# Attention over 64 head-blocks, then a routed FFN: all probability blocks turned through DRAM, and P·V one step later

**Profile.** One profiled execution on the slowest core, in us unless ns is written; L12 is line 12 of the kernel. 1 busy time (PEld: TensorE's weight loads), 2 busy tenths in 40 slices (PEclk: granted clock), 3 DMA queues, 4 the chain that ended last, 5 costly groups with the idle time before them and its releaser, 6 DMA issues.

```text
span 826.0 us, 12667 instructions
## 1 busy us (share of the span) xinstructions
PE 819.4 (99%) x4198; PEld 698.1 (85%) x4198; DVE 591.0 (72%) x982; ACT 386.7 (47%) x957; POOL 264.5 (32%) x239
## 2 busy tenths in 40 slices
PE   9999999999999999999999999999999999999998
PEld 7888888888888888888888888888888888888997
DVE  6865835845857787777777777767776777688873
ACT  5643633542552355845444544454445444473221
POOL 0000000000000002955555555555555555352221
PEclk9999999999999999999999999999999999999999
DMA  8446546748976446476766666667656655750331
GB/s 307 182 153 207 171 153 212 214 153 183 225 262 190 145 159 232 142 234 187 208 204 185 183 209 204 179 192 210 205 168 203 208 169 173 236 191 1 80 113 64
DMA packets 126464, 150.67 MB, mean 182 GB/s; under 512 B 13120, under 2 KB 80576, under 8 KB 126144
## 3 DMA queue, kind: packets, MB, share of 16 engines
q1 hardware_dynamic: 126400, 149.87, 59.3%
HBM read 97.91 MB, written 51.91 MB: 181 GB/s over the span
## 4 chain that ended last, share of the span: by engine, by line
PE 98%; DMA 1%; issue 0%; SPq 0%; ACT 0%; DVEq 0%; DVE 0%
PE ps L1324 18%; PE ps L1326 18%; PE ps L1325 18%; PE ps L1466 7%; PE ps L1468 7%; PE ps L1467 7%; PE ps L1432 7%; PE ps L1377 7%; PE ps L1517 1%; PE ps L1516 1%; PE ps L1515 1%; PE ps L1562 1%; PE ps L1561 1%; PE ps L1560 1%; PE ps L1335 1%; PE ps L1333 1%
## 5 line engine op out<-in xcount | busy, mean ns | idle before, releaser
L639 ACT ACTIVATE part<-ps 128x512 f32<-128x512 f32 x138 | 82.6, 598 | 294.7 <-PE ps L1326 294.7
L545 POOL TENSOR_TENSOR probs<-probs,row_scale 128x512 f32<-128x512 f32 x64 | 67.5, 1055 | 183.0 <-DVE row_scale L1160 182.8
L545 POOL TENSOR_TENSOR bias_mask<-room,mask_neg 128x512 f32<-128x512 f32 x64 | 74.3, 1162 | 123.1 <-DMA room<-bias 123.1
L1466 PE MATMUL ps<-wo_hi,at_hi 128*128 128x512 f32 x256 | 102.4, 400 | 0.0
L790 ACT ACTIVATE probs<-probs,neg_max 128x128 f32<-128x128 f32 x256 | 99.1, 391 | 3.2 <-DVE neg_max L1143 3.1
L1468 PE MATMUL ps<-wo_hi,at_lo 128*128 128x512 f32 x256 | 100.2, 391 | 0.0
L1467 PE MATMUL ps<-wo_lo,at_hi 128*128 128x512 f32 x256 | 99.6, 389 | 0.0
L1102 DVE TENSOR_TENSOR resid<-ps,resid 128x512 f32<-128x512 f32 x128 | 84.9, 684 | 18.5 <-PE ps L1468 18.4
L1324 PE MATMUL ps<-wide_hi,kw_hi 128*128 128x512 f32 x224 | 96.5, 431 | 0.0
L1326 PE MATMUL ps<-wide_hi,kw_lo 128*128 128x512 f32 x224 | 87.9, 392 | 0.0
L1325 PE MATMUL ps<-wide_lo,kw_hi 128*128 128x512 f32 x224 | 87.5, 391 | 0.0
(11 more groups left out here) (137 smaller groups left out, 1697.5 us busy)
## 6 DMA issues: line engine op xcount, KB each, us to landing
k_room<-stage SPq DMA_DIRECT2D x64, 256.0 KB, 2.2
v_room<-stage SPq DMA_DIRECT2D x64, 256.0 KB, 2.6
room<-k_room SPq DMA_DIRECT2D x64, 256.0 KB, 2.9
room<-v_room SPq DMA_DIRECT2D x64, 256.0 KB, 3.4
turn_room<-blocks_t SPq DMA_DIRECT2D x248, 64.0 KB, 1.8
probs_t<-turn_room SPq DMA_DIRECT2D x62, 256.0 KB, 3.9
kraw<-wqk SPq DMA_DIRECT2D x30, 512.0 KB, 5.0
room<-wv SPq DMA_DIRECT2D x16, 512.0 KB, 5.9
```

The source lines that it names most:

```text
L545: return nc.gpsimd.tensor_tensor(o, a, b, op)
L639: return nc.scalar.activation(o, i, ACT.Copy)
L1466: pe.matmul(ps_o[i][:, :], ah, wh, start=(h == 0), stop=False)
```

**Old kernel.**

| | us |
|---|---|
| median of 3 runs | 826.65 |
| profiled execution, device time | 827.87 |
| its span | 826.0 |
| TensorE busy | 819.4 (99%) |
| VectorE busy | 591.0 (72%) |
| ScalarE busy | 386.7 (47%) |
| GpSimd busy | 264.5 (32%) |
| share of TensorE in the chain that ended last | 98% |
| TensorE in the 10 us from 740 to 750 (last steps) | 10.00 |
| VectorE in the same 10 us | 8.81 |
| VectorE, 600 to 740, of 140 us | 104.76 |
| granted TensorE clock, mean | 0.999 |

**Task.**

```
x: (8, 128, 512)   ctx: (8, 128, 512)   mask, position_bias (32, 128, 128)
# cross attention, 32 heads of 128
xn = rmsnorm(layernorm(x)) * ln_weight
q = xn @ w_q.T ; k = ctx @ w_k.T ; v = ctx @ w_v.T      # 512 -> 32*128 each
p = softmax(where(mask, q k^T + position_bias, -inf)) ; p = where(mask, p, 0)
x = x + layernorm(x) + (p v) @ w_out.T
# routed low-rank FFN, 8 experts of rank 16
y = layernorm(x)
w = softmax(per expert (y Wq . y Wk) / sqrt(32))
x = x + y + y W^T + b + sum_e w_e (y A_e^T) Bm_e^T
```

**Patch.**

- P·V stands four steps behind the scores (LAG 3 to 4), the output product six.
- Every block is turned by VectorE and DRAM; the TensorE turns, ScalarE's copies of them, and the special PSUM banks for P·V are gone. The DRAM room for turned blocks has four places in place of two; the stores count on one semaphore for each parity. The turned block s-2 is loaded in step s, behind the stores of block s-1.
- V for block s is loaded in step s.
- K's first two loads are issued one transfer earlier.
- FFN's W and Wq are loaded in pieces over the four steps of group 14.
- The product sum c22 moves from j = 3 to j = 2, behind the maximum.
- Warm-up waits on VectorE's memset alone.
- The turn of the last batch's routed activations stands ahead of the adapters of the batch before it.

```diff
-LAG = 3
-HEAD_TURNS = 3
-TAIL_TURNS = BLOCKS - 5
+LAG = 4
+ROOMS = 4
...
+                else:
+                    for cell in range(4):
+                        sp.wait_ge(spilled[0][cell], 16)
+                    sp.wait_ge(x_lo_done, 1)
+                    sp.wait_ge(x_summed, 1)
+                    load_k(0)
+                    load_k(1)
                 spill(n, 3)
-            (the same seven lines stood here)
...
             def store_blocks(s):
+                sp.wait_ge(blocks_turned, s + 1)
+                if s >= ROOMS:
+                    sp.wait_ge(probs_turned[s % 2], 16 * room_turns(s - ROOMS))
+                store_squares(s)
...
             def load_turned(s):
+                sp.wait_ge(blocks_out[s % 2], 64 * room_turns(s))
+                if s >= 2:
+                    sp.wait_ge(pv_done, s - 1)
+                sp.dma_start(probs_t[:, s % 2, :], turn_room[s % ROOMS]).then_inc(probs_turned[s % 2], 16)

             for s in range(BLOCKS):
-                if s > 0 and not by_pe(s - 1):
+                if s > 0:
                     store_blocks(s - 1)
                 if s + 4 < BLOCKS:
                     sp.wait_ge(scores_done, s + 1)
                     load_k(s + 4)
...
-                if LAG <= s < BLOCKS - 1:
-                    sp.wait_ge(pv_done, s - 2)
-                    load_v(s + 1)
-                if s > 0 and not by_pe(s - 1):
-                    load_turned(s - 1)
+                if s >= LAG:
+                    sp.wait_ge(pv_done, s - LAG + 1)
+                    load_v(s)
+                if s >= 2:
+                    load_turned(s - 2)
...
+            load_turned(BLOCKS - 2)
+            store_blocks(BLOCKS - 1)
+            load_turned(BLOCKS - 1)
...
@@ ScalarE @@
-                if s - 2 >= TAIL_TURNS:
-                    probs_out(s - 2)
-                if s == 2:
-                    probs_out(0)
-                if s in (3, 4):
-                    probs_out(s - 2)
...
@@ VectorE @@
-                if j == 3 and n < UNITS:
-                    c22_sum(n)
                 (bias added, maximum taken)
+                if j == 2 and n < UNITS:
+                    c22_sum(n)
-                if s > 0 and not by_pe(s - 1):
+                if s > 0:
                     turn_blocks(s - 1)
...
@@ TensorE @@
                 if s > 0:
                     scores(s)
-                if s == 2:
-                    turn_probs(0)
                 if n < UNITS:
                     product(n, (1, 6, 7, 4)[j])
-                if s in (3, 4):
-                    turn_probs(s - 2)
                 if s >= LAG:
                     probs_v(s - LAG)
                 if n < UNITS and j != 2:
                     product(n, (2, 5, 0, 3)[j])
                 if s >= LAG + 2:
                     output(s - LAG - 2)
-                if s > TAIL_TURNS:
-                    turn_probs(s - 1)
...
+            probs_v(BLOCKS - 4)
+            output(BLOCKS - 6)
             probs_v(BLOCKS - 3)
             output(BLOCKS - 5)
+            output(BLOCKS - 4)
             probs_v(BLOCKS - 2)
-            output(BLOCKS - 4)
-            turn_probs(BLOCKS - 1)
             output(BLOCKS - 3, (0,))
             probs_v(BLOCKS - 1)
...
+                if b == B - 1:
+                    pe.wait_ge(u_done, b + 1)
+                    pe.wait_ge(ut_lo, b)
+                    pe.transpose(ps_ut[:, 0:P], u_sb[b % 2], ident[:, :]).then_inc(ut_done, 1)
                 if b > 0 and b != B - 2:
                     add_adapters(b - 1)
-            b = B - 1
-            pe.wait_ge(u_done, b + 1)
-            pe.transpose(ps_ut[:, 0:P], u_sb[b % 2], ident[:, :]).then_inc(ut_done, 1)
-            add_adapters(b)
+            add_adapters(B - 1)
```

More of the change, by code:

```diff
@@ L92, in build @@
         stat_room = nc.dram_tensor("stat_room", (1, 2 * B * P), F32, kind="Internal").ap()
-        turn_room = nc.dram_tensor("turn_room", (2, P, HALF * P), F32, kind="Internal").ap()
+        turn_room = nc.dram_tensor("turn_room", (ROOMS, P, HALF * P), F32, kind="Internal").ap()
         kw_hi = sb("kw_hi", [P, 2, 7, 2, P], F32R)
@@ L223, in build @@
         stored = sem("stored")
+        zeros_ready = sem("zeros_ready")
         ident_zero, consts_ready, mask_ready = sem("ident_zero"), sem("consts_ready"), sem("mask_ready")
@@ L247, in build @@
         exp_done, inv_done, scale_done, probs_ready = sem("exp_done"), sem("inv_done"), sem("scale_done"), sem("probs_ready")
-        pt_done, pt_copied = sem("pt_done"), sem("pt_copied")
-        blocks_turned, blocks_out, probs_turned = sem("blocks_turned"), sem("blocks_out"), sems("probs_turned", 2)
+        blocks_turned, blocks_out, probs_turned = sem("blocks_turned"), sems("blocks_out", 2), sems("probs_turned", 2)
         pv_done, at_hi_done, at_lo_done = sem("pv_done"), sem("at_hi_done"), sem("at_lo_done")
@@ L299, in build @@
         LAST_EARLY = PREPARED[Q0 + 1]
[L301 to L306, removed]
         def room_turns(s):
[L310 to L317, removed]
+            return s // 2 + 1
         FIRST_ROOM_Y = 2
         def y_trip(b):
-            return TAIL_TURNS - HEAD_TURNS + b - FIRST_ROOM_Y + 1
+            return BLOCKS + b - FIRST_ROOM_Y + 1
         def y_load(b):
-            return sum(s % 2 == b % 2 for s in range(HEAD_TURNS, TAIL_TURNS)) + (b - FIRST_ROOM_Y) // 2 + 1
+            return BLOCKS // 2 + (b - FIRST_ROOM_Y) // 2 + 1
         def turned_y(b):
@@ L445, in _ @@
                     spill(n + 1, 0)
-                spill(n, 3)
[L449 to L454, removed]
+                else:
[5 more added lines that the diff above has]
+                    load_k(1)
+                spill(n, 3)
             sp.wait_ge(x_summed, 4)
@@ L470, in _, with store_squares @@
                 load_v(s)
-            def store_squares(parity):
-                rows = turn_room[parity].rearrange("(k c) (q f) -> c k q f", c=SQUARE, f=P)
+            def store_squares(s):
+                rows = turn_room[s % ROOMS].rearrange("(k c) (q f) -> c k q f", c=SQUARE, f=P)
                 for q in range(P // SQUARE):
-                    sp.dma_start(rows[:, :, q, :], blocks_t[SQUARE * q:SQUARE * (q + 1), parity, :].rearrange(
-                        "p (k f) -> p k f", f=P)).then_inc(blocks_out, 16)
+                    sp.dma_start(rows[:, :, q, :], blocks_t[SQUARE * q:SQUARE * (q + 1), s % 2, :].rearrange(
+                        "p (k f) -> p k f", f=P)).then_inc(blocks_out[s % 2], 16)
             def store_blocks(s):
[L479 to L482, removed]
+                sp.wait_ge(blocks_turned, s + 1)
+                if s >= ROOMS:
+                    sp.wait_ge(probs_turned[s % 2], 16 * room_turns(s - ROOMS))
+                store_squares(s)
             def turn_y(b):
@@ L486, in turn_y @@
                 sp.wait_ge(probs_turned[b % 2], 16 * (y_load(b) - 1))
-                store_squares(b % 2)
-                sp.wait_ge(blocks_out, 64 * y_trip(b))
+                store_squares(b)
+                sp.wait_ge(blocks_out[b % 2], 64 * y_load(b))
                 sp.wait_ge(pv_done, BLOCKS)
@@ L492, in turn_y @@
                     sp.wait_ge(yt_lo, b - 1)
-                sp.dma_start(probs_t[:, b % 2, :], turn_room[b % 2]).then_inc(probs_turned[b % 2], 16)
+                sp.dma_start(probs_t[:, b % 2, :], turn_room[b % ROOMS]).then_inc(probs_turned[b % 2], 16)
             def load_turned(s):
-                sp.wait_ge(blocks_out, 64 * (s - HEAD_TURNS + 1))
-                sp.wait_ge(pv_done, s - 1)
-                sp.dma_start(probs_t[:, s % 2, :], turn_room[s % 2]).then_inc(probs_turned[s % 2], 16)
+                sp.wait_ge(blocks_out[s % 2], 64 * room_turns(s))
+                if s >= 2:
+                    sp.wait_ge(pv_done, s - 1)
+                sp.dma_start(probs_t[:, s % 2, :], turn_room[s % ROOMS]).then_inc(probs_turned[s % 2], 16)
             for s in range(BLOCKS):
                 g, j = s // NB, s % NB
-                if s > 0 and not by_pe(s - 1):
+                if s > 0:
                     store_blocks(s - 1)
@@ L511, in _ @@
                     load_bias(g + 1)
[L512 to L516, removed]
+                if g == G - 2:
+                    if j == 0:
+                        sp.wait_ge(q_raw_lo, PAIRS - 1 - LAST_EARLY)
+                        sp.wait_ge(q_sum_lo, PAIRS - 1 - LAST_EARLY)
+                    sp.dma_start(fw_raw[:, j, :], f_w[:, j, :]).then_inc(fw_in, 16)
+                    if j % 2 == 1:
+                        sp.dma_start(fq_raw[:, j - 1:j + 1, :], f_wq[:, j - 1:j + 1, :]).then_inc(fq_in, 16)
                 if s == NB * (G - 1):
@@ L519, in _ @@
                     sp.dma_start(fk_raw, f_wk).then_inc(fka_in, 16)
+                if s == NB * (G - 1) + 1:
                     sp.dma_start(fa_raw, f_a).then_inc(fka_in, 16)
                     sp.dma_start(bm_sb, f_bm).then_inc(bm_in, 16)
-                if LAG <= s < BLOCKS - 1:
```

(53 more changed lines are left out.)

**Outcome.** Change in run time: +0.93%.

| | before | after |
|---|---|---|
| median, us | 827.03 (826.61 to 827.23, 6 runs) | 834.42 (832.33 to 837.82, 6 runs) |
| profiled execution, its span | 826.0 | 832.9 |
| TensorE busy | 819.4 | 819.8 |
| VectorE busy | 591.0 | 604.2 |
| mean granted TensorE clock of the profiled run | 0.999 | 0.998 |

The ratio is 1.0093 (95% interval 1.0081 to 1.0105): slower by 7.4 us, outside the range given. TensorE lost 32 turning instructions, and yet its busy time is no shorter (819.8 us against 819.4), and its share of the longer span fell to 98%.

The account below looks back on a forecast made before the run. The prediction took TensorE to bound the kernel (busy 819.4 of 826.0 us, 98% of the chain of waits). It summed 826.65 - 5.3 + 4.5 + 1.5 = 827.3 us, range 823.8 to 830.5.

Parts of the forecast that it names:

- the range given: Whole kernel: 823.8 to 830.5 us, with chances 0.31 faster, 0.36 the same, 0.33 slower.
- TensorE sets the time, eight turns of 0.44 us go, 3.5 us: TensorE's list: only its instructions and stalls count; eight turns of 0.44 us each go, saving 3.5 us together.
- The last routing's earlier turn: End of the kernel: the last batch's earlier turn hides a 0.37 us wait and a little more, saving 0.5 us.
- K's early load: K's loads: issuing them earlier may save 0.2 us.
- The wait before the first P·V through DRAM, 1.1 us, goes: TensorE ahead of the first P·V that came through DRAM: its stall of about 1.1 us goes.
- The head: block 0 waits 3 us, block 2 waits 2 us: First steps: first P·V's load, behind block 1's stores, stalls about 3 us; block 2 comes about 2 us late.
- the sum of 4.5 us: First steps: the stall for the first P·V and block 2's lateness together add 4.5 us.
- The price of a wait is its length: First and last steps: stalls entered the sum as 4.5 and 1.5 us, with no term for a lower clock.
- The tail loses 1.5 us, for VectorE and for block 61: Last four steps: 1.5 us of stall, for VectorE's added 0.65 us turns and block 61's load behind block 62's stores.
- the slower end that the prediction allowed: First four blocks each wait for loads taking 5 us under store traffic, and the last steps stall 3 us: 830.5 us.
- In between, nothing: Middle steps: turned blocks land some 5 us ahead of need, as before, so nothing is gained or lost.

**Why the prediction failed.**

The prediction was 827.3 us, no change; it measured 834.42, 7.4 us slower. The main cause is that the first three and last five probability blocks, turned by TensorE before, now go through DRAM, in stretches where TensorE then has to wait for VectorE, for ScalarE or for a load. With those eight back on TensorE, the FFN's weights loaded as before and block 58's load issued ahead of them, the kernel took 829.84 us, 3.2 us over the kernel before in place of 7.4. The other 3.2 us came with the rest of the change and were not taken apart. In the profiled runs the loss lies in two stretches, about 4.0 us in the head (the first steps) and 3.9 us in the tail (the last steps, and what follows them up to the FFN's second batch).

Step by step:

- *TensorE sets the time, eight turns of 0.44 us go, 3.5 us.* Right as a count. But in the head and the tail TensorE is not ahead of the others by enough to keep that gain.
- *The last routing's earlier turn gives 0.5 us, K's early load 0.2 us.* The first was right: from the second batch's turn in the FFN to the end the changed kernel took 63.08 us in place of 63.62. The kernel before with these two moves and that of the sum c22 alone took 826.34 us against 827.54. K's share is not shown: the first scores of the kernels with the early load started anywhere from 319.91 to 321.44 us, against 321.35 before.
- *The wait before the first P·V through DRAM, 1.1 us, goes.* It went, and others came in its place.
- *The head: block 0 waits 3 us, block 2 waits 2 us.* The mechanism was right: the load stands behind the next block's stores. It was issued at 338.0 us where 338.4 was forecast (the terms given, 334.5 + 0.7 + 1.9, come to 337.1, and the K load took 0.4, so that 0.9 us of it had no term). Block 0 stood 1.5 us, for its P·V started 3.1 us after that issue and not 3.9, and block 2 stood 3.0 us, 5.1 us from issue to P·V. The two misses cancel: the sum of 4.5 us came out by luck. With blocks 0, 1 and 2 loaded one step earlier in SyncE's list, the stretch from the first scores to those of block 58 fell from 393.35 to 390.14 us. So it is mostly the place in the list that costs in the head, not the way through DRAM. That kernel as a whole still took 834.22 us: in its profiled run the tail was 2.6 us longer. The Trainium skill, page "DMA: Bandwidth & Descriptors", section "Anatomy of one DMA — SWDGE (gpsimd) path", says that DMA engines do not wait on semaphores and that the issuing sequencer does. The trace agrees for SyncE: VectorE's turn of block 1 ended at 335.68 us, its four stores left from 335.71 us on, and block 0's load only behind them.
- *The price of a wait is its length.* This failed, and the sum had no term for it. Behind block 2's wait TensorE ran 4.4 us at a granted clock of 0.61, passes up to 0.43 us apart in place of 0.23: 1.7 us more. With it the head's stands and slow stretch come to 1.5 + 3.0 + 1.7 = 6.2 us where 4.5 were forecast. The Trainium skill, page "TensorE: Matmul & The Clock Gate", Part 1, has the array at either full or half rate, with 426.7 ns between 512-column passes at the lower; the 0.43 us here agree. Every one of the six runs of the changed kernel had a mean clock of 0.996 to 0.999.
- *The tail loses 1.5 us, for VectorE and for block 61.* This is the term that failed most: from the scores of block 58 to the FFN's second batch 3.9 us were lost net, and that already has the 2.2 us of the last five turns off it. So some 6 us were lost there, and even the slower end that the prediction allowed, 3 us, was half of it. VectorE was named rightly: TensorE's idle time there was 1.4 us for its residual sums and 1.2 us for the low parts of P·V, but block 61 stood only 0.2 us, and block 58, which was not named, 0.8 us. Two things were left out. First, the FFN loads: in pieces they hold ScalarE 3.6 us for W's last piece and 3.0 us for A, ahead of the exponentials; loaded whole, in a kernel whose head TensorE turned, they hold P·V of block 58 for 3.25 us, since its load is issued behind 1.5 MB of weights. Changing only the FFN loads gave little either way (833.54 us in the changed kernel, 828.19 in the kernel before). Second, what the rest of the change does at the end: with all eight turns back, the stretch from the last scores to the FFN's second batch still took 2.0 us more than its work, in part in short waits for the same two results of VectorE.
- *In between, nothing.* Right: in both traces the scores of block 8 to those of block 58 take 348.01 us.

What stays open: of the 3.2 us left with all turns back, the trace places 2.0, in the profiled run that was the fastest of four. K's early load, the move of c22 and that of the last routing are not the cause, since alone they cost nothing. What is left is P·V four steps behind, the load of a turned block one step later, the four DRAM places, and the single PSUM bank that every P·V now shares; before, blocks 1 and 61 had a bank of their own and did not wait for the low part of the block ahead. None of these was run alone. With the head's turns back the median fell by 2 us but the profiled head by 3.5; the four or six runs of each of these kernels spread over 2 to 6 us, those of before over 1 to 2.

**What to carry to other kernels.**

Where one engine is 99% busy, taking work off it gains only where the others are ahead; at the start and end of a pipelined loop, where steps are shorter, follow one block through every engine and through the one list that issues all transfers, and ask what stands in front of its load. A load that a late block needs and weights for the next stage share that list: together they delay the block, in pieces they delay the engine that wants the last piece. Put the loads that something waits for first, and expect the next wait to show: with block 58's load put ahead of the weights its 3.25 us went, and blocks 59 and 61 waited 1.04 and 2.10 us.

**What the runs showed of the hardware.**

- A stand of TensorE of 2.98 us was followed by 4.4 us at a granted clock of 0.61, one of 2.10 us by the same; stands of 4.20 and 3.91 us were followed by 4.4 us and more at 0.50; one of 3.25 us and one of 2.42 us by no low clock at all (0.23 us between passes), and stands of 1.5 us by none. So a wait of 2 to 3 us costs 1.7 us more in some traces and nothing more in others, and its length alone does not tell which. The Trainium skill, page "TensorE: Matmul & The Clock Gate", Part 1, says that the gate's window runs free of the kernel, which would fit that; no run here tests it.
- The low-clock stretch is counted as busy. The changed kernel had 819.8 us of TensorE busy time with it; with the first loads issued one step earlier, the same work on TensorE and no such stretch, it had 818.4 us.
